# Routed experts between two graph networks: a region of rows for each expert, expert blocks that start before the last rows are sent, and DMA transposes in the recurrent loop

## What was changed

Each expert owns a region of 8704 rows in `slots`, so a row's place is the start of the region plus its rank, and no table of blocks is needed to send it. From the counts after three quarters of the tokens a first table of 15 full blocks is made; those run as soon as the first 96 sends have landed, and the other sends are issued by GpSimd between the stores of the first eight blocks, four before each block. A second table covers the rest, and rows behind each region's end are overwritten with an empty block. One row now serves both of a token's choices: it carries both shares, and the expert stage works out which applies. In the gated loop the transposes of the state, of the first rows and of the router's rows are DMA transposes rather than TensorE transposes with ScalarE copies. In the relational steps the router works on two groups at a time, both normalizations run on ScalarE, and the three powers of a step become one.

```diff
-ROW = 2 * P + 4
+ROW = 2 * P + 8
+EARLY = 5 * RING
+CARRY = 4
 RELS = 39
 AS = 16.0
...
+def send(pool, k, slots, sem, n):
+
+    t, c = n // 2, n % 2
     pool.indirect_dma_start(
         out=slots, out_offset=bass.IndirectOffsetOnAxis(ap=k["pos"][:, c, t:t + 1], axis=0),
-        in_=k["ROWS32"][:, t, :], in_offset=None).then_inc(sent[2 * (b % 2) + h], 16)
+        in_=k["ROWS32"][:, t, :], in_offset=None).then_inc(sem, 16)
+
+
...
+def early_table(dve, k, B, done):
+
+    link = linked(dve, B)
+    whole_blocks(dve, k, B, BLK, ALU.is_ge)
+    sum_up(dve, k, B)
+    link(dve.tensor_scalar(B.step[:, :], B.full[:, :], -float(BLK), float(k["CAP"]), ALU.mult, ALU.add))
+    link(dve.tensor_tensor(B.cut[:, :], B.upto[:, :], B.full[:, :], ALU.subtract))
+    link(dve.tensor_scalar(B.cut[:, :], B.cut[:, :], float(EARLY), None, ALU.min))
+    link(dve.scalar_tensor_tensor(out=k["taken"][:, :], in0=B.upto[:, :], scalar=float(EARLY), in1=B.cut[:, :],
+                                  op0=ALU.min, op1=ALU.subtract))
+    owners(dve, k, B, 0, EARLY)
+    dve.tensor_copy(k["start_row"][:, 0:EARLY], B.row[:, 0:EARLY]).then_inc(done, 1)
...
+            def begin(g, p):
+                wait_from(sp, end_ps, g - QUAD + 1)
+                for q in range(GT):
+                    sp.dma_start_transpose(hT[p][:, :, q * P:(q + 1) * P], tile_of(ROWS, GT * g + q)[:, 0:2 * P])\
+                        .then_inc(begun[p], 16)
+
+            def over(n, p):
+                sp.wait_ge(h_lo, n + 1)
+                sp.dma_start_transpose(tok[p][:, :, :, :].rearrange("p s q d -> p (s q) d"), flat(hT[p]))\
+                    .then_inc(tok_in[p], 16)
+
+            def turn(g):
+                sp.wait_ge(s_lo, g + 1)
+                wait_from(sp, s_ps, g - 1)
+                for q in range(GT):
+                    sp.dma_start_transpose(xT[g % 2][:, :, q * P:(q + 1) * P], tile_of(ROWS, GT * g + q)[:, 0:2 * P])\
+                        .then_inc(turned[g % 2], 16)
+
+            def step(m, it, l, p):
+                if l == 0:
+                    begin(QUAD * it + p, p)
+                if it and 2 <= m % PER < 2 + QUAD:
+                    turn(QUAD * (it - 1) + m % PER - 2)
+                if m >= 2 and (m - 2) % PER < PER - QUAD:
+                    over(m - 2, (p - 2) % QUAD)
+
+            steps(sp, step)
...
                 if l:
-                    pe.wait_ge(h_lo, m - QUAD + 1)
-                    if l == 1 and p == 0:
-                        pe.wait_ge(start_H, QUAD * it + QUAD)
-                    turn_over(p).then_inc(tok_ps, 1)
-                else:
-                    if it:
-                        end(it - 1, p)
-                    wait_from(pe, start_H, QUAD * it + p)
-                    start(QUAD * it + p)
-                second = gates(m - 1) if m else None
-                if l:
-                    pe.wait_ge(tok_sb, 2 * QUAD * it + QUAD * (l - 1) + p + 1)
-                wait_from(pe, agg_lo, m)
-                aggregate(it, l, p)
-                if second:
-                    second()
+                    pe.wait_ge(tok_in[p], 16 * (2 * it + l))
+                elif it:
+                    end(it - 1, p)
+                aggregate(m, it, l, p)
+                if m:
+                    gates(m - 1)
                 if it:
                     router(it - 1, m % PER)
...
+                    pool.wait_ge(begun[p], 64 * (it + 1))
+                    pool.tensor_tensor(H[p][:, :], hT[p][:, 0, :], hT[p][:, 1, :], ALU.add).then_inc(start_H, 1)
                     pool.wait_ge(start_H, QUAD * it + p + 1)
-
+                    if it:
+                        norm_root(QUAD * (it - 1) + p)
                 pool.wait_ge(z_sb, m + 1)
                 pool.tensor_tensor(Z[p % 2][:, :], Z[p % 2][:, :], H[p][:, :], ALU.mult).then_inc(zh_sb, 1)
-                if it and l == 0:
-                    norm_root(QUAD * (it - 1) + p)
                 b, n = gone(m)
                 if b >= 0:
                     for i in range(n, min(n + SENDS, 2 * T)):
...
         def _(sp):
             def load(b):
-                sp.dma_start_transpose(xT[b % RING][:, :, :], x_rows[BLK * b:BLK * (b + 1), 0:2 * P])\
+                row = sp.value_load(start_row[0:1, b:b + 1], min_val=0, max_val=k["DUMP"])
+                sp.dma_start_transpose(xT[b % RING][:, :, :], x_rows[bass.ds(row, BLK), 0:2 * P])\
                     .then_inc(x_loaded[b % RING], 16)
-
-            def tag(b):
-                sp.dma_start(label[:, GT * b:GT * (b + 1), :], tags[:, GT * b:GT * (b + 1), P:P + 2])\
+                return row
+
+            def read_tags(b, row):
+                wait_from(sp, homes, b // RING)
+                sp.dma_start(label[:, GT * b:GT * (b + 1), :],
+                             slots[bass.ds(row, BLK), P:P + 4].rearrange("(q p) c -> p q c", p=P))\
                     .then_inc(tagged[b % RING], 16)
-            load(0)
-            for b in range(2):
-                load(b + 1)
-                tag(b)
+
+            def tail(e):
+                row = sp.value_load(end_row[0:1, e:e + 1], min_val=0, max_val=k["DUMP"])
+                sp.dma_start(slots[bass.ds(row, BLK), :], slots[k["DUMP"]:k["DUMP"] + BLK, :]).then_inc(tails, 16)
+
+            sp.wait_ge(sent[0], 16 * N_EARLY)
+            rows = {}
+            for b in ring:
+                rows[b] = load(b)
+                read_tags(b, rows[b])
             for b in range(NBLK):
+                if b == RING:
+                    sp.wait_ge(counted, 1)
+                if RING <= b < RING + E:
+                    tail(b - RING)
+                if b + RING == EARLY:
+                    sp.wait_ge(listed, 1)
+                    sp.wait_ge(tails, 16 * E)
+                    sp.wait_ge(sent[1], 16 * (N_ALL - N_EARLY))
                 if b + RING < NBLK:
                     sp.wait_ge(h_ps, 4 * b + 4)
-                    load(b + RING)
-                if b + 2 < NBLK:
-                    if b:
-                        sp.wait_ge(y_sb, b)
-                    tag(b + 2)
+                    rows[b + RING] = load(b + RING)
+                if 1 <= b and b + 2 < NBLK:
+                    read_tags(b + 2, rows.pop(b + 2))
 
         @block.gpsimd
         def _(pool):
+            def pass_on(n):
+                send(pool, k, slots, sent[n >= N_EARLY], n)
+            for n in range(first, N_EARLY):
+                pass_on(n)
             for b in range(NBLK):
+                n = max(first, N_EARLY) + CARRY * b
+                for i in range(n, min(n + CARRY, N_ALL)):
+                    pass_on(i)
                 pool.wait_ge(y_sb, b + 1)
                 for q in range(GT):
                     pool.indirect_dma_start(
                         out=k["results"][m],
-                        out_offset=bass.IndirectOffsetOnAxis(ap=label[:, GT * b + q, 0:1], axis=0),
-                        in_=ys[b % RING][:, q * P:(q + 1) * P], in_offset=None, bounds_check=2 * k["NT"] * P - 1,
+                        out_offset=bass.IndirectOffsetOnAxis(ap=home[:, GT * b + q:GT * b + q + 1], axis=0),
+                        in_=ys[b % RING][:, q * P:(q + 1) * P], in_offset=None, bounds_check=2 * NT * P - 1,
                         oob_is_err=False).then_inc(y_stored[b % RING], 16)
...
+            def addresses(b, i):
+
+                for j in ring:
+                    dve.wait_ge(tagged[j], 16 * (i + 1))
+                tags = label[:, bass.ds(GT * b, GT * RING), :].bitcast(F32)
+                word = lambda n: tags[:, :, n].rearrange("p (b q) -> p b q", q=GT)
+                three = lambda a: a[:, bass.ds(GT * b, GT * RING)].rearrange("p (b q) -> p b q", q=GT)
+                mine = owned[:, bass.ds(b, RING)].rearrange("p (b o) -> p b o", o=1).to_broadcast([P, RING, GT])
+                dve.tensor_tensor(chosen[:, :, :], word(3), mine, ALU.is_equal).then_inc(match, 1)
+                dve.wait_ge(match, i + 1)
+                dve.tensor_tensor(part[:, :, :], chosen[:, :, :], word(2), ALU.mult).then_inc(weight, 1)
+                dve.scalar_tensor_tensor(out=three(home), in0=chosen[:, :, :], scalar=-float(NT * P), in1=word(0),
+                                         op0=ALU.mult, op1=ALU.add)
+                dve.wait_ge(weight, i + 1)
+                dve.tensor_tensor(three(share), part[:, :, :], word(1), ALU.add).then_inc(homes, 1)
+
+            late_counts(dve, k, B, counted)
...
+BATCH = 2
+ROUTED = 5
+EARLY_BATCH = 5
+
+
+def relational_sends(NG):
+
+    first = ROUTED + BATCH - 1 + 2
+    n = NG + ROUTED + 2
+    return [0 if s < first else 4 * BATCH if s < NG else CARRY for s in range(n)]
+
+
+def batch_at(s, late):
+
+    n = s - late - ROUTED - BATCH + 1
+    return (n // BATCH, late) if n >= 0 and n % BATCH == 0 and n // BATCH < 16 // BATCH else (None, None)
 
...
+            def roots(s):
+                lo, hi = 0 if s < NG else GT, 3 * GT if 3 <= s < NG + 3 else GT
                 if s < NG:
```

(122 more changed lines are left out.)

743 lines of the change are left out of this document (392 added, 351 removed).

## The computation

```python
def _L0_gnn_ref(x, adj, weight, w_ih, w_hh, b_ih, b_hh):
    A = (adj != 0).astype(x.dtype)
    h = x
    for i in range(3):
        m = jnp.einsum('bnd,de->bne', h, weight[i])
        aggr = jnp.einsum('bst,bsd->btd', A, m)
        h = _gru_cell(aggr, h, w_ih, w_hh, b_ih, b_hh)
    return h
...
def _L0_ffn_ref(x, Wg, bg, W1, b1, W2, b2):
    gate_scores = jnp.einsum('bsd,ed->bse', x, Wg) + bg
    topk_scores, topk_idx = jax.lax.top_k(gate_scores, 2)
    topk_probs = jax.nn.softmax(topk_scores, axis=-1)
    combine = jnp.sum(topk_probs[..., None] * jax.nn.one_hot(topk_idx, 8), axis=-2)
    for e in range(8):
        h = jax.nn.relu(jnp.einsum('bsd,hd->bsh', x, W1[e]) + b1[e])
        y = jnp.einsum('bsh,dh->bsd', h, W2[e]) + b2[e]
        out = out + combine[..., e:e + 1] * y
...
def _direction(x, W, Wg, b, bg, adj, rel_ids):
    h = x @ W.T
    g = h @ Wg.T
    vals = (h[:, :, None, :] + b) * jax.nn.sigmoid(g[:, :, None, :] + bg)
    onehot = (adj[..., None] == rel_ids).astype(h.dtype)
    return jnp.einsum('bnmr,bmrd->bnd', onehot, vals)
...
x = x + _L0_gnn_ref(_layernorm(x), adj, ...)
x = x + _L0_ffn_ref(_layernorm(x), ...)
x = x + _L1_gnn_ref(_layernorm(x), nodemask, adj, ...)
x = x + _L1_ffn_ref(_layernorm(x), ...)
```

## Baseline

| what | value |
|---|---|
| median of 3 runs | 1668.36 us (1653.63 to 1675.03) |
| the profiled execution, its own time | 1667.23 us |
| its span | 1665.4 us |
| busy: PE, DVE, ACT, POOL | 973.9, 1030.8, 720.1, 784.9 us |
| set-up and first norm, to about | 95 us |
| gated loop, and the tail behind it | 95 to 495 us, 495 to 626 us |
| experts 1 | 626 to 905 us |
| relational steps, and the tail behind them | 905 to 1255 us, 1255 to 1320 us |
| experts 2, then the last gather and sum | 1320 to 1612 us, to 1665 us |

### Its profile

One profiled execution on the slowest core, in us unless ns is written; L12 is line 12 of the kernel. 1 busy time (PEld: TensorE's weight loads), 2 busy tenths in 40 slices (PEclk: granted clock), 3 DMA queues, 4 the chain that ended last, 5 costly groups with the idle time before them and its releaser, 6 DMA issues. The chain is left out here.

```text
span 1665.4 us, 23930 instructions
## 1 busy us (share of the span) xinstructions
PE 973.9 (58%) x6939; PEld 565.2 (34%) x6940; DVE 1030.8 (62%) x2686; ACT 720.1 (43%) x1213; POOL 784.9 (47%) x763
## 2 busy tenths in 40 slices
PE   2069686776741508898886155453510298888840
PEld 1034343433421504554554033232310155544520
DVE  5967868678675526665656276777753166666645
ACT  0158565556542416665655033222310255756620
POOL 2322214535555824655656122184766356665650
PEclk9999888888875559999998555555555699989975
DMA  7067000000003443433321411021111223332309
GB/s 177 0 243 259 1 1 20 20 19 25 22 23 132 138 134 65 76 73 68 73 56 25 154 39 40 19 70 49 38 37 45 61 65 77 73 73 69 63 3 302
DMA packets 207838, 121.84 MB, mean 73 GB/s; under 512 B 136912, under 2 KB 182098, under 8 KB 207480
## 3 DMA queue, kind: packets, MB, share of 16 engines
q1 hardware_dynamic: 179048, 80.45, 18.6%
q0 software_dynamic: 18176, 33.88, 6.3%
q10 hardware_dynamic: 10512, 6.29, 1.4%
HBM read 37.11 MB, written 66.72 MB: 62 GB/s over the span
## 5 line engine op out<-in xcount | busy, mean ns | idle before, releaser
L615 POOL DMA_INDIRECT slots<-ROWS,pos x256 | 273.8, 1070 | 96.4 <-issue 69.9
L1210 POOL DMA_INDIRECT results<-e1ys,e1label x156 | 170.5, 1093 | 156.7 <-DVE e1ys L1309 112.6
L1210 POOL DMA_INDIRECT results<-e2ys,e2label x156 | 170.5, 1093 | 135.7 <-issue 74.1
L1118 POOL TENSOR_TENSOR a_gates<-a_gates,a_state 128x512 f32<-128x512 f32 x48 | 61.0, 1270 | 222.3 <-ACT a_gates L889 221.0
L1272 ACT ACTIVATE e1hf<-psum,VT 128x512 f32<-128x512 f32 x156 | 104.8, 689 | 115.5 <-PE psum L344 80.9
L1272 ACT ACTIVATE e2hf<-psum,VT 128x512 f32<-128x512 f32 x156 | 104.4, 689 | 101.2 <-PE psum L344 51.0
L1290 DVE SCALAR_TENSOR_TENSOR e2hs<-e2hf,e2hs 128x512 f16<-128x512 f32 x156 | 102.5, 690 | 49.7 <-ACT e2hs L1277 40.8
L1290 DVE SCALAR_TENSOR_TENSOR e1hs<-e1hf,e1hs 128x512 f16<-128x512 f32 x156 | 102.4, 689 | 43.5 <-ACT e1hs L1277 31.3
L1240 PE MATMUL psum<-W,e2hs 128*128 x624 | 115.5, 279 | 11.5 <-issue 6.9
L1240 PE MATMUL psum<-W,e1hs 128*128 x624 | 114.1, 279 | 8.0 <-issue 5.7
L1242 PE MATMUL psum<-W,e2hs 128*128 x624 | 110.6, 222 | 9.5 <-issue 9.4
(11 more groups left out here) (330 smaller groups left out, 2787.4 us busy)
## 6 DMA issues: line engine op xcount, KB each, us to landing
slots<-W SPq DMA_DIRECT2D x78, 260.0 KB, 3.7
c_G<-results SPq DMA_DIRECT2D x32, 256.0 KB
d_G<-results SPq DMA_DIRECT2D x32, 256.0 KB, 6.2
slots<-ROWS,pos POOLq DMA_INDIRECT x256
kept<-a_norm SPq DMA_DIRECT2D x4, 1024.0 KB, 4.3
W<-kept SPq DMA_DIRECT2D x2, 2048.0 KB, 9.7
out_dram<-X ACTq DMA_DIRECT2D x16, 256.0 KB, 5.9
results<-e1ys,e1label POOLq DMA_INDIRECT x156
```

The source lines that it names most:

```text
L615: pool.indirect_dma_start(out=slots, out_offset=bass.IndirectOffsetOnAxis(ap=k["pos"][:, c, t:t + 1], axis=0), in_=k["ROWS32"][:, t, :], i ...
L1118: pool.tensor_tensor(Z[p % 2][:, :], Z[p % 2][:, :], H[p][:, :], ALU.mult).then_inc(zh_sb, 1)
L1210: pool.indirect_dma_start(out=k["results"][m], out_offset=bass.IndirectOffsetOnAxis(ap=label[:, GT * b + q, 0:1], axis=0), in_=ys[b % RING ...
```

## A guess before measuring

The kernel was taken to run in stages, each layer's gathers waiting until every routed row is sent, with no engine full in relational steps. Sum: 1668 - 50 - 30 - 45 - 35 + 20 = 1528; predicted 1530 us, range 1465 to 1610.

## On the chip

Slower: a run takes 1.0% more time than it did.

| what | before | after |
|---|---|---|
| median of 30 runs each, on the same chip | 1665.09 us (1646.97 to 1675.03) | 1678.41 us (1668.89 to 1686.85) |
| ratio of the times, 95% interval | | 1.010 (1.008 to 1.012) |
| span of the profiled execution | 1665.4 us | 1675.7 us |
| mean granted TensorE clock | 0.770 | 0.745 |

What follows compares the result with a forecast made beforehand.

Steps and rivals of the forecast that it cites:

- layer 2 starts earlier: Gap before layer 2's experts: only 96 of 128 sends precede the first block, giving back about 50 us of TensorE's 61.6 us wait.
- layer 1 starts earlier: Before layer 1's experts: the earlier start gives about 30 us, since preparing weights fills much of the same tail.
- relational steps: Relational stage: normalizations move to ScalarE and three powers become one, 2.5 to 3 us less per step, some 45 us in 16.
- gated loop: Gated loop, 48 steps of 8.3 us: transposes and copies leave TensorE and ScalarE for DMA, 0.7 us a step, 35 us.
- sends given back in the first blocks: Expert blocks: GpSimd issues eight transfers instead of four, about 10 us against a 7.2 us block; charged 10 us per layer, 20 total.
- The named way to slower: Gated loop: late DMA turns drop the clock from 0.86 to 0.50, costing 163 us more, total about 1725 us; slower 0.04.

## Afterwards

### Why the prediction was wrong

The forecast was 1530 us, faster with a chance of 0.90; the kernel took 1678.41 us, 1.0% more than before. The main cause: the 32 sends of a layer that were moved between the stores of the first eight blocks are not hidden there. The two expert stages became 38.8 and 44.3 us longer, 83 us together, while the earlier starts brought 56.6 and 10.3 us, 67 us together. On one chip, a kernel with all sends ahead of the first block had stages of 284.3 and 280.2 us, and one with the sends between the stores (its gated state turned on TensorE) 321.6 and 322.8 us. That is 1.25 us for each of the 64 sends, about what GpSimd takes for one, 0.96 us and 0.30 us of issue. So a send that was moved into the expert stage cost its whole time again there. Behind it stand two smaller misses: a new order of the pieces in a gated step cost 45.8 us, and two norms on ScalarE cost 19.3 us.

That does not make the old place of the sends free. With all sends ahead of the blocks the gap to layer 2 was 90.2 us and the tail of layer 1 146.5 us, where the changed kernel has 51.7 and 127.3, and that kernel took as long as the one before (ratio 0.997, 0.994 to 1.0005). On one chip it had stages shorter by 79.9 us, and gaps ahead of them longer by 58.4 us, than the kernel with the sends between the stores: the overlap as built loses about 20 us, where its two terms less their charge were to gain 60.

Term by term, by stages of the two traces:

| term of the sum | forecast, us | measured, us |
|---|---|---|
| layer 2 starts earlier | -50 | -56.6 |
| layer 1 starts earlier | -30 | -10.3 |
| relational steps | -45 | -12.5 |
| gated loop | -35 | -3.7 |
| sends given back in the first blocks (measured: the two expert stages, 66.6 of it in the first eight blocks) | +20 | +83.1 |
| not in the sum: set-up, way to the relational steps, end | 0 | +10.2 |
| all | -140 | +10 |

- **The charge of 20 us for sends in the first blocks** is the largest miss. It set eight transfers, 10 us, against a block of 7.2 us and let the ring of buffers hide part. GpSimd's own time, which it priced, is in fact hidden there: with four small powers in the place of the four sends, 4.3 us against 5.1, GpSimd never stood idle, and the first eight blocks took 62.4 and 63.9 us, against 65.1 and 65.6 without powers. What it left out is what a row of transfers does to the other engines. While GpSimd issued 16 of them end to end, from 628.2 to 649.0 us, TensorE crawled from about 636 us on, and VectorE and ScalarE stood for 17 and 18 us. All resumed within 3 us of the last transfer. GpSimd itself then stood 5.5 us for the late blocks, so it was not the limit either. The kernel with powers crawled in the same way only when it issued 20 stores in a row behind the eighth block: one block took 17.5 us instead of 9.8. So the step that failed was to price a transfer on its issuing engine alone. What the other engines lack during the burst isn't shown: the profile calls it "issue" and "remote".
- **The gated loop** was to gain 0.7 us a step from DMA transposes. It gained 3.7 us in all, and its first twelve steps, without the router, rose from 67.6 to 83.1 us. The transposes of the state didn't do that: with the state turned on TensorE again these steps took 85.0 us. The change also reordered the pieces of a step, which I read in the diff and gave no price: VectorE forms the new state after the products of the next candidate, and ScalarE's part of the state, and the turn, follow it. With the old order and the DMA transposes the loop took 328.3 us, 45.8 less, and the twelve steps 65.9 us. Against the kernel before that is a gain of 49.5 us, more than the term of 35; but it isn't the gain that was forecast. The twelve steps gained 1.7 us, 0.14 a step, and the other 47.8 us lie in the steps that hold the router, where the change did several things at once; what they owe to DMA transposes isn't shown. The failed step is that an order within a pipelined step was taken as free. The trace of after pointed the wrong way here: TensorE's wait carries the name of the DMA transpose (81.4 us over the loop), which is only the last link behind a late state.
- **The relational steps** were to gain 2.5 to 3 us each from the norms' move to ScalarE. Steps without the router rose from 15.1 to 16.8 us; the 12.5 us gained came from elsewhere in the stage, where before two steps took 27.5 us each and after none took more than 18.3. The eight norms of a step take 0.48 us each on ScalarE and 0.36 on VectorE. The Trainium skill, "ScalarE: Activation LUTs", section "What ACT_TABLE_LOAD costs", gives an activation 186 ns, 0.833 ns per column and about 93 ns per operand of one value a partition; an estimate from it for 128 columns with scale and bias is 480 ns. The trace agrees: 479 and 483 ns. With the norms back on VectorE, and all else of the change kept, the steps took 219.2 us, which is 31.8 less than before, and a plain step about 14.1 us. So the norms lie on the chain of the step, and their move cost 2.7 us of it; eight times 0.12 us is only 1.0 of that, and the rest, perhaps what else stands behind the norms on ScalarE, isn't shown. The failed step was to subtract VectorE's busy time in a stretch in which, as the forecast itself said, no engine was full.
- **Layer 1** gave 10.3 of 30 us. The forecast named the preparation of weights as a bound and still took 30 of the 40.8 us that TensorE waited. In the changed kernel GpSimd stands idle 77.7 us just before the first blocks, so the sends no longer set the start. When the old order of pieces let the loop end 44 us earlier, the tail behind it stayed at 128.0 us (127.3 in the changed kernel). So other work that starts with the tail sets it, and not the sends; which, isn't shown. The early start itself is worth 17.7 us here: the tail took 146.5 us with all sends ahead of the blocks and 128.7 without, on one chip.
- **Layer 2** was right in its mechanism: the gate that waited for all sends was what the wait of 61.6 us showed. The 56.6 us against 50 are partly luck: on one chip the gap took 90.2 us with all sends first and 49.6 without, so the early start itself is worth 40.6 us, and the rest of the 56.6 came with other parts of the change.
- **The named way to slower**, the gated loop falling to a granted clock of 0.50, did not come: from 190 to 480 us it was 0.85 before and after. What made the kernel slower was the charge that the sum held to be small.

### What to carry to other kernels

Work moved off a gap and into a busy stage can cost there all that it cost before. To add up what its engine will issue per block isn't enough: look in the trace before for what the other engines do while that engine issues in a row, and count how long such a row becomes. Read an order of pieces in a pipelined step as a term with its own price: who forms the value that the next step needs, and after what. Where no engine is full, moving an instruction to an emptier engine need not pay: it can be slower there and still lie on the chain.

### What the runs showed that was not expected

In these runs indirect transfers that GpSimd issued in a long row held up TensorE, and with it the stage. In the burst of 16 from 628.2 to 649.0 us the stall began about 8 us in and ended 2.5 us after its last transfer; TensorE's matmuls came 0.7 to 1.4 us apart instead of 0.2 us. With powers between every four stores GpSimd was never idle from 641 to 709 us, and TensorE did not crawl; with the 20 stores that followed in a row it did, from about 14 us into them until the last. The Trainium skill, "SBUF — State Buffer", section "SBUF: two separate sides", says that within the engine side only the port pair shared by GpSimd and VectorE contends, and that TensorE and ScalarE never wait. That rule speaks of SBUF's ports alone, and by it no port would hold TensorE or ScalarE here; TensorE crawled and ScalarE stood 17.9 us all the same. So what held TensorE is not in that rule, and no run here shows what it is, nor whether ScalarE was held by more than TensorE's late products. The kernel before shows the beginning of the same thing with half the transfers. Its timeline of TensorE, in a burst of eight stores that began at 637.05 us:

```profile
644.74 0.22 PE L1242 MATMUL psum<-W,e1hs 128*128 x1 [0.72 <-issue]
645.49 0.38 PE L342 MATMUL psum<-e1xT,W 128*128 128x512 f16 x1 [0.54 <-issue]
```

The gaps start 7.7 us into that burst, about as late as in the one of 16. Eight in a row are through about 4 us later, and sixteen are not. Eight already cost something: on the chip of the kernel with all sends first, the powers between the stores brought the fifth block's result 8.3 and 6.4 us sooner. Shorter rows with the sends in them were not tried.
